# Cross attention's values times probabilities as pairs of 64-row matmuls into two PSUM banks, and the low parts of the probabilities ahead of a rotation's sum

**Profiler page.** One profiled execution on the slowest core, in us unless ns is written; L12 is line 12 of the kernel. 1 busy time (PEld: TensorE's weight loads), 2 busy tenths in 40 slices (PEclk: granted clock), 3 DMA queues, 4 the chain that ended last, 5 costly groups with the idle time before them and its releaser, 6 DMA issues.

```text
span 841.1 us, 14286 instructions
## 1 busy us (share of the span) xinstructions
PE 743.8 (88%) x5022; PEld 614.5 (73%) x5024; DVE 673.1 (80%) x1084; ACT 374.8 (45%) x998; POOL 460.1 (55%) x422
## 2 busy tenths in 40 slices
PE   5769897679689999999999999999989999999693
PEld 5548795467568787877878787787878777787571
DVE  6896879886896978779696877869696787869897
ACT  4577797552343334244234424433433444343332
POOL 4764656755574547347444734664473556355256
PEclk9999999979899999999999999999999999999886
DMA  8000000013122010201201020110002010000002
GB/s 307 2 1 1 2 1 16 23 64 113 57 82 76 1 51 0 75 0 50 75 0 50 0 75 0 50 52 23 19 31 75 0 50 12 0 3 23 1 9 92
DMA packets 9518, 32.80 MB, mean 39 GB/s; under 512 B 1296, under 2 KB 1424, under 8 KB 7056
## 3 DMA queue, kind: packets, MB, share of 16 engines
q1 hardware_dynamic: 9104, 31.37, 10.7%
q0 software_dynamic: 384, 1.05, 0.4%
HBM read 30.32 MB, written 2.10 MB: 39 GB/s over the span
## 4 chain that ended last, share of the span: by engine, by line
PE 56%; DVE 27%; issue 13%; ACT 1%; DMA 1%; POOL 1%; DVEq 0%; SPq 0%; POOLq 0%; ACTq 0%
PE bank L324 16%; PE bank L326 15%; PE bank L325 15%; PE bank L520 5%; DVE rope_s_sb L1254 4%; DVE rope_s_sb L1253 4%; DVE vdl_sb L1264 2%; PE bank L439 2%; DVE pT1l_sb L1330 1%; DVE pT2l_sb L1390 1%; DVE rot_sb L1250 1%; DVE stat_sb L1159 1%; DVE xn_sb L1168 1%; DVE shift_sb L1296 1%; DMA wq_raw_sb<-wq 1%
## 5 line engine op out<-in xcount | busy, mean ns | idle before, releaser
L324 PE MATMUL bank<-xTh_sb,wqh_sb 128*128 128x512 f32 (+1 forms) x320 | 123.2, 385 | 2.5 <-DVE rope_s_sb L1254 2.2
L325 PE MATMUL bank<-xTl_sb,wqh_sb 128*128 128x512 f32 (+1 forms) x320 | 121.1, 378 | 0.0
L326 PE MATMUL bank<-xTh_sb,wql_sb 128*128 128x512 f32 (+1 forms) x320 | 120.7, 377 | 0.0
L324 PE MATMUL bank<-woh_sb,o2h_sb 128*128 128x512 f32 x256 | 103.6, 405 | 1.8 <-DVE o2l_sb L1270 1.8
L325 PE MATMUL bank<-wol_sb,o2h_sb 128*128 128x512 f32 x256 | 101.5, 396 | 0.0
L326 PE MATMUL bank<-woh_sb,o2l_sb 128*128 128x512 f32 x256 | 101.3, 396 | 0.0
L651 ACT ACTIVATE q2h_sb<-rot_sb 128x512 bf16<-128x512 f32 x64 | 40.4, 631 | 136.4 <-DVE rot_sb L1257 136.4
L1257 DVE TENSOR_TENSOR rot_sb<-rot_sb,rope_s_sb 128x512 f32<-128x512 f32 x80 | 85.2, 1065 | 3.4
L1075 POOL TENSOR_TENSOR s_sb<-s_sb,rs_sb 128x512 f32<-128x512 f32 x30 | 30.7, 1044 | 93.9 <-DVE rs_sb L1386 93.9
L943 POOL TENSOR_TENSOR wol_sb<-wo_raw_sb,woh_sb 128x512 fp32r<-128x512 f32 x36 | 46.2, 1318 | 53.6 <-ACT woh_sb L651 53.6
L1280 DVE TENSOR_TENSOR x_sb<-x_sb,bank 128x512 f32<-128x512 f32 x64 | 43.9, 686 | 35.9 <-PE bank L326 35.2
(11 more groups left out here) (219 smaller groups left out, 2411.8 us busy)
## 6 DMA issues: line engine op xcount, KB each, us to landing
wq_raw_sb<-wq SPq DMA_DIRECT2D x9, 1024.0 KB, 6.9
wo_raw_sb<-wo SPq DMA_DIRECT2D x8, 1024.0 KB, 4.8
wv_raw_sb<-wv SPq DMA_DIRECT2D x9, 256.0 KB, 2.7
wk_raw_sb<-wk SPq DMA_DIRECT2D x9, 256.0 KB, 3.0
x_sb<-x SPq DMA_DIRECT2D x8, 256.0 KB, 7.4
wq_raw_sb<-ctxT SPq DMA_DIRECT2D x2, 1024.0 KB, 5.1
out<-x_sb SPq DMA_DIRECT2D x8, 256.0 KB, 2.0
s_sb<-mask SPq DMA_DIRECT2D x4, 128.0 KB, 4.9
```

The lines of the kernel that those rows point to most:

```text
L324: nc.tensor.matmul(o, lhs[0], rhs[0], start=first, stop=False)
L325: nc.tensor.matmul(o, lhs[0], rhs[1], start=False, stop=False)
L326: return nc.tensor.matmul(o, lhs[1], rhs[0], start=False, stop=last)
```

**Timings so far.**

| | before |
|---|---|
| median of 3 runs | 840.0 us (838.84 to 842.53) |
| profiled execution, its own time | 842.91 us |
| its span in the profile | 841.1 us |
| TensorE matmul busy | 743.8 us, 88% |
| TensorE weight load busy | 614.5 us, 73% |
| VectorE busy | 673.1 us, 80% |
| ScalarE busy | 374.8 us, 45% |
| GpSimd busy | 460.1 us, 55% |
| granted TensorE clock, mean | 0.957 |

**Computes.**

```python
q = rope(layernorm(x) @ Wq)              # (16, 32, 64, 128)
k = rope(ctx @ Wk); v = ctx @ Wv         # (16, 8, 64, 128), each used by 4 query heads
scores = where(mask == 0, -1e9, q @ k.T / sqrt(128))
x = x + (softmax(scores) @ v).reshape(16, 64, 4096) @ Wo
```

**Modification.**

- `attend2` multiplies each batch's 64 rows of values by the same 64 rows of probabilities. The two batches of a pair go to two banks (`OU[0]`, `OU[1]`, now one tile `both` of two banks), and their three products alternate, batch 0, batch 1. There are 24 such matmuls a step, as before, of 64x256 in place of 128x256, and `v2` has no zeros.
- Two output tiles t share the two banks, so high and low parts of the outputs (`out_hi2`, `out_lo2`) are written two times a step with 1024 elements in place of four times with 512. `o2` holds both tiles.
- The fourth `attend2` of a step comes right behind the third, ahead of `projected(1)`.
- `rotate` is cut in `multiply` and `combine`. For the third rotation the low parts of the probabilities are written between the two.
- High and low parts of the values are one operation of 128 partitions each in place of two of 64.

```diff
-            v2 = [sb(late, f"v2{h}", [P, HB // 2, 2, P], F32R) for h in "hl"]
+            v2 = [sb(late, f"v2{h}", [P, HB // 2, P], F32R) for h in "hl"]
-            o2 = [[sb(late, f"o2{h}{i}", [P, J, P], F32R) for h in "hl"] for i in range(2)]
+            o2 = [[sb(late, f"o2{h}{i}", [P, 2 * J, 2, T], F32R) for h in "lh"][::-1] for i in range(2)]
...
-        PJ, SC, TR, OU = banks[0:2], banks[2:4], banks[4:6], banks[6:8]
+        PJ, SC, TR = banks[0:2], banks[2:4], banks[4:6]
+        both = common.enter_context(nc.psum_tensor("both", [P, 2, 512], F32))
+        OU = [both[:, b, :] for b in range(2)]
...
             def project_out2(i, t):
-                pe.wait_ge(a2.ou_lo, count(NO * i + t + 1))
+                if t % 2 == 0:
+                    pe.wait_ge(a2.ou_lo, count(NOU * i + t // 2 + 1))
...
             def attend2(i, t):
-                c = t // 2
-                pe.wait_ge(a2.tr_lo, count(TR2 * i + c + 2))
-                for b in range(2):
-                    m = passes(OU[t % 2][:, b * 256:(b + 1) * 256], [h[:, t, b, :] for h in v2],
-                               [h[:, t % 2, :, :].rearrange("p a c -> p (a c)") for h in pT2[c]], True, True)
-                m.then_inc(a2.ou, 1)
+                c, cols = t // 2, slice(t % 2 * 256, t % 2 * 256 + 256)
+                if t % 2 == 0:
+                    pe.wait_ge(a2.tr_lo, count(TR2 * i + c + 2))
+                if t == 2:
+                    pe.wait_ge(a2.ou_lo, count(NOU * i + 1))
+                for n, (u, v) in enumerate([(0, 0), (0, 1), (1, 0)]):
+                    for b in range(2):
+                        rows = slice(b * T, (b + 1) * T)
+                        m = nc.tensor.matmul(OU[b][:, cols], v2[u][rows, t, :],
+                                             pT2[c][v][rows, t % 2, :, :].rearrange("p a c -> p (a c)"),
+                                             start=n == 0, stop=n == 2)
+                if t % 2:
+                    m.then_inc(a2.ou, 1)
...
                     projected(0)
                     attend2(i - 1, 2)
+                    attend2(i - 1, 3)
                     projected(1)
-                    attend2(i - 1, 3)
                     projected(2)
...
-            def out_hi2(i, t):
-                act.wait_ge(a2.ou, count(NO * i + t + 1))
-                out_hi(t, OU[t % 2], o2[t % 2][0]).then_inc(a2.ou_hi, 1)
+            def out_hi2(i, c):
+                act.wait_ge(a2.ou, count(NOU * i + c + 1))
+                rounded(by_batch(o2[c][0]), attended).then_inc(a2.ou_hi, 1)
...
-            def out_lo2(i, t):
-                dve.wait_ge(a2.ou_hi, count(NO * i + t + 1))
-                out_lo(OU[t % 2], o2[t % 2]).then_inc(a2.ou_lo, 1)
+            def out_lo2(i, c):
+                dve.wait_ge(a2.ou_hi, count(NOU * i + c + 1))
+                tt(by_batch(o2[c][1]), attended, f32(by_batch(o2[c][0])), ALU.subtract).then_inc(a2.ou_lo, 1)
...
                 def turn(n):
-                    rotate(a2, i, hf, n, cos, [sin[0:64], sin[64:128]])
+                    multiply(a2, i, hf, n, cos, [sin[0:64], sin[64:128]])
+                    if n != 2:
+                        combine(a2, i, hf, n)
...
                 if not first:
                     probs_lo(i - 1, 0)
                     probs_lo(i - 1, 1)
+                combine(a2, i, hf, 2)
                 turn(3)
                 lo(0)
-                lo(1)
                 turn(4)
                 add(0)
-                lo(2)
+                lo(1)
                 add(1)
-                lo(3)
                 add(2)
...
-                tt(v2[1][0:64, :, 0, :], v[0:64], f32(v2[0][0:64, :, 0, :]), ALU.subtract)
-                tt(v2[1][64:128, :, 1, :], v[64:128], f32(v2[0][64:128, :, 1, :]), ALU.subtract).then_inc(a2.tr_lo, 1)
+                tt(v2[1][:, :, :], TR[0][:, :].rearrange("p (b d) -> p b d", b=4), f32(v2[0][:, :, :]),
+                   ALU.subtract).then_inc(a2.tr_lo, 1)
```

More of the change, by code:

```diff
@@ L48 @@
 SC2, TR2 = 2, 3
-NO = 4
+NO, NOU = 4, 2
 LAG = 5
@@ L159, in build @@
             rest = [sb(late, "rest", [P, HT])[:, :], xn[:, 1, :]]
-            v2 = [sb(late, f"v2{h}", [P, HB // 2, 2, P], F32R) for h in "hl"]
-            s2 = [sb(late, f"s2_{c}", [P, 2, 4, T]) for c in range(2)]
+            v2 = [sb(late, f"v2{h}", [P, HB // 2, P], F32R) for h in "hl"]
+            with ExitStack() as scores:
+                s2 = [sb(scores, f"s2_{c}", [P, 2, 4, T]) for c in range(2)]
+            o2 = [[sb(late, f"o2{h}{i}", [P, 2 * J, 2, T], F32R) for h in "lh"][::-1] for i in range(2)]
             pT2 = [[sb(late, f"pT2{h}{i}", [P, 2, 2, P], F32R) for h in "hl"] for i in range(2)]
-            o2 = [[sb(late, f"o2{h}{i}", [P, J, P], F32R) for h in "hl"] for i in range(2)]
         cT_raw = wq_raw
@@ L177, in build @@
         y3 = [v[:, :] for v in rot]
-        banks = [common.enter_context(nc.psum_tensor(f"bank{i}", [P, 512], F32)) for i in range(8)]
-        PJ, SC, TR, OU = banks[0:2], banks[2:4], banks[4:6], banks[6:8]
+        banks = [common.enter_context(nc.psum_tensor(f"bank{i}", [P, 512], F32)) for i in range(6)]
+        PJ, SC, TR = banks[0:2], banks[2:4], banks[4:6]
+        both = common.enter_context(nc.psum_tensor("both", [P, 2, 512], F32))
+        OU = [both[:, b, :] for b in range(2)]
         ident = const[:, C_ID:C_ID + P]
@@ L253, in norm_bank, with one_out, by_batch @@
             return TR[0] if 4 <= n < 2 * NT - 2 else TR[n % 2]
+        def one_out(bank):
+            return bank.rearrange("p (b j t) -> p b j t", b=2, j=J)
+        attended = both[:, :, :].rearrange("p b (u t) -> p b u t", t=T)
+        def by_batch(o):
+            return o[:, :, :, :].rearrange("p u b t -> p b u t")
         def pieces(raw_or_split):
@@ L386, in project_out2 @@
                 for j in range(J):
-                    m = passes(SC[t % 2][:, :], [h[:, j, :] for h in o2[t % 2]], [h[:, j, :] for h in wo], j == 0, j == J - 1)
+                    mine = [h[:, J * (t % 2) + j, :, :].rearrange("p b t -> p (b t)") for h in o2[t // 2]]
+                    m = passes(SC[t % 2][:, :], mine, [h[:, j, :] for h in wo], j == 0, j == J - 1)
                 m.then_inc(a2.wo, 1)
@@ L630, in _ @@
             attend2(last, 2)
+            attend2(last, 3)
             turn_quantized(1)
             projected(1)
-            attend2(last, 3)
             feed(0)
@@ L739, in values_hi2 @@
                 act.wait_ge(a2.tr, count(TR2 * i + 1))
[L740 to L746, removed]
-            def out_hi2(i, t):
-                act.wait_ge(a2.ou, count(NO * i + t + 1))
-                out_hi(t, OU[t % 2], o2[t % 2][0]).then_inc(a2.ou_hi, 1)
+                rounded(v2[0][:, :, :], TR[0][:, :].rearrange("p (b d) -> p b d", b=4)).then_inc(a2.tr_hi, 1)
+            def out_hi2(i, c):
+                act.wait_ge(a2.ou, count(NOU * i + c + 1))
+                rounded(by_batch(o2[c][0]), attended).then_inc(a2.ou_hi, 1)
             def keep_rows(r):
@@ L767, in _ @@
                     act.wait_ge(a1.ou, t + 1)
-                    out_hi(t, OU[0], o1[0]).then_inc(a1.ou_hi, 1)
+                    rounded(o1[0][:, :, :].rearrange("p j (b t) -> p b j t", b=2), one_out(OU[0])).then_inc(a1.ou_hi, 1)
                 if ahead and u in (1, 2, 3):
@@ L850, in step2 @@
                     out_hi2(i - 1, 0)
-                    out_hi2(i - 1, 1)
                 query(3)
@@ L856, in step2 @@
                 if not first:
-                    out_hi2(i - 1, 2)
+                    out_hi2(i - 1, 1)
                 middle(i, hf, 4)
-                if not first:
-                    out_hi2(i - 1, 3)
                 next_piece(4)
@@ L915, in _ @@
             out(0)
-            out(1)
             keep_turned(0)
@@ L919, in _ @@
             integers(2)
-            out(2)
+            out(1)
             keep_turned(1)
-            out(3)
             keep_turned(2)
@@ L1240, in positions, with multiply @@
                 ts(pos_u[:, :], pos_f[:, :], 0.0, float(MAXPOS - 1), ALU.max, ALU.min).then_inc(pos_self, 1)
-            def rotate(a, i, hf, n, cos, sin):
+            def multiply(a, i, hf, n, cos, sin):
                 ps = PJ[(n + 1) % 2]
@@ L1254, in rotate, with combine @@
                 tt(v(sin_part[0:64, :]), v(ps[64:128, :]), sin[1], ALU.mult).then_inc(a.bank_free, 1)
+            def combine(a, i, hf, n):
+                m = NROPE * i + n
+                r = rot[(n + hf) % 2][:, :]
                 dve.wait_ge(a.rot_a, count(2 * m + 2))
@@ L1269, in out_lo @@
                 h, l = (v[:, :, :].rearrange("p j (b t) -> p b j t", b=2) for v in o)
-                return tt(l, bank[:, :].rearrange("p (b j t) -> p b j t", b=2, j=J), f32(h), ALU.subtract)
-            def out_lo2(i, t):
-                dve.wait_ge(a2.ou_hi, count(NO * i + t + 1))
-                out_lo(OU[t % 2], o2[t % 2]).then_inc(a2.ou_lo, 1)
+                return tt(l, bank, f32(h), ALU.subtract)
+            def out_lo2(i, c):
```

(12 more changed lines are left out.)

**Estimate beforehand.** It took the loop of VectorE and TensorE as the bound: -0.7 us matmuls, +0.65 wider operation, less up to 0.7 for the sum and 0.3 slack, taken as -0.4 us a step, 6 us over 16 steps: 834 us, range 824 to 852.

**After the run.** The kernel now needs 1.3% more time.

The changed kernel took 850.0 us (median of 4 runs, 848.6 to 855.4), the kernel before 839.6 us (4 runs, 838.8 to 842.5). The ratio is 1.013, with a 95% interval of 1.0078 to 1.0181: slower by 1.3 per cent, clear of the noise, though TensorE now does less.

The account below looks back on a forecast made before the run.

Parts of the forecast that it names:

- the strongest way to the other side: Granted clock falls behind the new wait ahead of the Wo projections: about 1.5 us a step, kernel about 850 us; slower 0.35.
- The wider operation costs 0.65 us a step, the matmuls give back 0.7: Per cross attention step: low part of outputs covering both tiles adds 0.65 us; side-by-side 64-row matmuls behind first Wo save 0.7.
- The slack that the prediction set against it: Ahead of the Wo projections: 0.3 us between the first low part of the outputs and TensorE's start, subtracted from the cost.
- Up to 0.7 us less where the sum no longer meets GpSimd: VectorE's chain in a step: a sum that no longer runs beside GpSimd's work saves up to 0.7 us.
- The fall of the clock costs about 1.5 us a step, half of it new: Right ahead of the Wo projections: a clock fall behind the new wait, about 1.5 us a step; slower 0.35.
- the wait at the new place: TensorE's wait for the outputs' low part, right ahead of the Wo projections: some 2 us or more.

**Why the kernel became slower, and why the prediction was wrong.**

The prediction said 834 us with a range of 824 to 852; the kernel went from 839.6 to 850.0 us, ratio 1.013 (1.0078 to 1.0181). The direction and the size were wrong; the strongest way to the other side that it named, a fall of the clock ahead of the matmuls by Wo at about 850 us, is what happened. That its number, 850, came out too is in part luck: it priced 0.75 us of new loss in every step, and in the trace the falls came in four steps of fourteen, each dearer than that, beside a loss that has nothing to do with the clock.

- **The main cause: TensorE's idle time became one wait right ahead of the matmuls by Wo, and the falls of the granted clock behind it landed on the path.** Before, TensorE waited 0.87 or 1.77 us for the low parts of the probabilities, ahead of a projection whose end had slack; where the clock fell (to 0.51 for 3 us) a step grew by 0.6 us. In the changed kernel it waits 1.6 us in the shorter steps, 2.9 us in the six longer ones and 1.9 us in the last step for the low part of the outputs; the clock falls to 0.50 in three of the six and in the last, and the three took 39.4 to 40.6 us where a longer step without a fall takes 38.0 or 38.6. Filling the wait with matmuls that nobody reads, so that no datum came earlier, removed every fall in these steps and brought the kernel from 850.0 to 843.1 us; the ratio to the kernel before went from 1.013 to 1.0007 (0.9989 to 1.0025). With the wait of the kernel before filled too, 1.9 us of the 6.6 us that the 14 steps had lost in the traces were left: 4.7 us came with the falls. The Trainium skill, "TensorE: Matmul & The Clock Gate", section "What's actually happening", puts it that activity releases the throttle; by that, matmuls whose results are thrown away count as well, and the trace agrees, as the clock stayed at 1.00 behind them.

- **"The wider operation costs 0.65 us a step, the matmuls give back 0.7": the first was nearly right, the second was mis-sized.** One low-part operation of 1024 elements ends 0.53 us later than one of 512 (1.22 in place of 0.69 us), in every step. The slack that the prediction set against it was there: the first Wo matmul of a shorter step came only 0.29 us later (23.13 to 23.42 us). But the stretch from it to the next scores shrank by 0.21 us (13.07 to 12.86), not 0.7. Pairs do run side by side, 0.12 us a pair, but going from 128 rows to 64 and back costs about 0.2 us each way in a group, so 12 matmuls went from 1.4 to 1.1 us and not to 0.7; and the first Wo matmul, now behind a wait, takes 0.34 us in place of 0.23. Together a shorter step went from 36.20 to 36.28 us where the prediction had 0.4 us less: no gain left at full clock. With the outputs written per tile again, all else changed, shorter steps took 35.75 us and the kernel 840.8 us, ratio 0.9987 (0.9968 to 1.0006), though falls remained. The wide operation is thus the second cause. The two shares don't add up: taking out either one alone brought the kernel back to the time before. The Trainium skill, the same page, section "Part 3: Packing small matmuls", has a packed group last one matmul's duration plus about 4 ns for each further tile. For a pair in the middle of a group the trace agrees (0.12 us, what one 128-row matmul took); at each end of the group it shows about 0.2 us more.

- **"Up to 0.7 us less where the sum no longer meets GpSimd": true of that sum, and given back by the next.** The third rotation's sum fell from 1.39 to 0.68 us, and the fourth's, which now began during a GpSimd operation of 1.17 us, rose from 0.69 to 1.51 us. The low parts of the probabilities came 1.4 us sooner in the step (16.64 in place of 18.06 us), the low part of the outputs at 22.15 us as before, in the longer steps 0.24 us sooner. The early parts only let TensorE run ahead into its next wait. With this order alone put into the kernel before, the time was 839.9 us, ratio 0.9988 (0.9965 to 1.0011): steps without a fall were 0.1 to 0.3 us shorter, and five longer ones had a fall and took 39.2 us.

- **"The fall of the clock costs about 1.5 us a step, half of it new", named as a rival and put at nothing in the sum: this is the step that failed, together with the 0.7 us for the matmuls.** The trace before already showed a fall behind a wait of 1.77 us, and the prediction itself put the wait at the new place at some 2 us or more; it still took the sum without it as the likeliest case. The three longer steps with a fall took 1.4 to 2.6 us more than one at full clock of 38.0 us (0.8 to 2.0 more than one of 38.6), the last step with its fall 1.6 us more than before (36.31 to 37.94 us). No shorter step had a fall behind its wait of 1.6 us.

- **The 64-row matmuls aren't what lowers the clock.** With matmuls of 128 rows and only the order changed, the clock fell over the Wo matmuls too, in five longer steps. With the order undone and 64-row matmuls kept, it fell in all six, hidden over a projection, and the kernel took 846.2 us, ratio 1.0071 (1.0054 to 1.0088). It kept the wide operation (first Wo matmul at 23.43 us of a shorter step); that this makes up the rest of its loss was not shown, as its trace has only 2.0 us more than before in the 14 steps.

- **Left open.** The part behind the 14 steps is 3.2 us longer in the changed kernel's trace. Filling the wait of 2.15 us there took 2.4 us off it in a trace, but not off the timed ratio (1.0127, 1.0092 to 1.0162), which four runs with a spread of 7 us leave open. The traces hold 5.7 of the 10.5 us between the medians. How many steps have a fall probably differs between executions, which would fit the spread of 848.6 to 855.4 us: of the eight timed runs of the changed kernel with and without that last wait filled, the three slowest (851.9, 853.8 and 855.4 us) had a mean granted clock of 0.944 to 0.945, the other five (847.0 to 851.0 us) 0.952 to 0.959. That goes together, but no run tested it. The stretch ahead of the steps was 4.2 us shorter in the changed kernel's trace but 2.9 us of that were gone in another execution with the same code there, so most of it isn't the change's.

**What to carry to other kernels.**

When two engines form a loop, taking work or a wait from one of them only moves the idle time to the next place where it waits; find that place first and ask what stands behind it. If the matmuls behind a wait like these (1.8 to 2.9 us here) are on the path, price a fall of TensorE's clock there, and test it by filling the wait with unread matmuls: if the time falls with more work, it was the clock. And merging two evictions into a wide one delays the first consumer by the second half, here 0.53 us in every step, of which 0.3 us was slack; the matmuls gave back 0.21.

**What the runs showed of the hardware.**

- Matmuls that nobody reads, 6 of 512 columns in a wait of 1.6 us and 11 in one of 2.9, kept the granted clock at 1.00 in all 14 steps; the kernel went from 850.0 to 843.1 us, and its ratio to the kernel before from 1.013 to 1.0007.
- A longer wait didn't make a fall certain: 2.9 us ahead of the Wo matmuls came with a fall in three of six steps, while 1.87 us ahead of `attend2` was followed by one in six of six, in one trace of each kernel. The same fall of some 3 us cost 0.6 us of a step where slack stood behind it (38.0 to 38.6 us) and 1.4 us where the Wo matmuls did (38.0 to 39.4 us).
- Two 64-row matmuls into two banks ran in the time of one of 128 rows (0.12 us a pair of 256 columns), and going from 128 rows to 64 and back cost about 0.2 us each way (0.4 us for a group of 6 pairs).
